# A decoder block whose attention, cross attention and experts run tile by tile

## What was changed

Scores, maxima, turned scores, exponentials and weighed values are split by tile: tile 0 (near) has its own smaller tiles of 256 keys in four steps of four heads, tile 1 eight steps of two heads. The maxima go in five groups (two of tile 0, three of tile 1) where there were four of both. Tile 0 then runs to the end of its cross attention while tile 1 is still in self attention, the nine expert steps of tile 0 are all ahead of those of tile 1, and the rest of tile 1's attention stands among tile 0's expert steps. ScalarE's table is loaded twice more (exponential and back) among the expert steps. Copies of the values, of the weighed values and of x4 out of PSUM move from ScalarE to VectorE. Expert steps run with three hidden buffers where there were four, and PE banks are dealt out anew. Some semaphores are merged.

```diff
-STEPS = [(0, 0), (1, 0)] + [(e + 2 * (1 - u), u) for e in range(SLICES - 2) for u in (0, 1)] + [(SLICES - 2, 1), (SLICES - 1, 1)]
-LEAD = 3
-HIDDEN_BANKS = (0, 6, 7, 1)
-DOWN_BANKS = ((2, 5), (3, 4))
+STEPS = [(e, u) for u in (0, 1) for e in range(SLICES)]
+LEAD = 2
+HIDDEN_BANKS = (4, 3, 1)
+DOWN_BANKS = ((5, 0), (2, 6))
...
+            def near_exponents(g):
+                if g >= 2:
+                    act.wait_ge(pv_done[0], g - 1)
+                act.wait_ge(st_ps[0], g + 1)
+                do(prob0[:, g % 2].rearrange("p r a w -> p r (a w)"), banks[:, 4:6, 0:2 * NEAR_WIDTH], ACT.Exp,
+                   scale=SCORE_SCALE).then_inc(exp_done[0], 1)
 
...
-            for n in range(4, NPAIR):
+            maxima(4)
+            for n in range(3, NPAIR - 1):
                 exponents(n)
-            act.wait_ge(attT_ps, 1)
...
+            def context_weights(u):
+                act.wait_ge(cs_sub, u + 1)
+                do(pc[u], pc[u], ACT.Exp).then_inc(cp_ready, 1)
                 for half in range(2):
                     act.wait_ge(cpT_ps, 2 * u + half + 1)
-                    do(pT[:, 2 * half:2 * half + 2, u * P:(u + 1) * P], tiles(bank[6 * u + half][:, 0:2 * P]),
+                    do(pT[:, 2 * half:2 * half + 2, u * P:(u + 1) * P], tiles(bank[(FIRST, SECOND)[half][u]][:, 0:2 * P]),
                        ACT.Copy).then_inc(cpT_sb, 1)
+
...
+            context_weights(0)
+            exponents(NPAIR - 1)
+            context_rows(0)
             act.preload_act_table(ACT.Silu)
...
             hidden(0)
             hidden(1)
-            act.wait_ge(x5T_ps, 2)
-            do(x5T[:, P:Q], bank[4][:, 0:P], ACT.Copy).then_inc(x5T_sb, 1)
+            gate_half(0)
             hidden(2)
-            gate_half(0)
             hidden(3)
             hidden(4)
+            act.preload_act_table(ACT.Exp)
+            context_weights(1)
+            act.preload_act_table(ACT.Silu)
+            hidden(5)
+            context_rows(1)
+            hidden(6)
+            turned_x5(1)
+            hidden(7)
+            hidden(8)
             gate_half(1)
-            for n in range(5, len(STEPS)):
+            for n in range(9, len(STEPS)):
                 hidden(n)
...
+            row_maxima(*range(6))
+            parts_of_maxima(0, lambda: row_maxima(6), lambda: row_maxima(7))
+            row_maxima(*range(8, 12))
+            parts_of_maxima(1, lambda: row_maxima(12), lambda: row_maxima(13))
+            row_maxima(14, 15)
+            parts_of_maxima(2, lambda: row_maxima(16), lambda: row_maxima(17))
+            live(0, POOL_QUADS)
+            row_maxima(18, 19)
+            values_of(0)
+            parts_of_maxima(3, lambda: row_maxima(20), nothing)
+            weighed(0)
+            row_maxima(21)
+            turned_weighed(0)
+            row_maxima(22)
+            self_stats(0)
+            row_maxima(23)
+            norm_apply(4, 0, (0,), residual, x4)
+            parts_of_maxima(4, nothing, nothing)
+            turned_x4(0)
+            context_scores(0)
+            live(1, 6)
             attended_rows(0)
+            live(1, 7)
+
             dve.wait_ge(res_ps[4], 1)
-            norm_stats(5, (0,), in_own_bank(2))
-            attended_rows(1)
-            norm_apply(5, 0, (0,), in_own_bank(2), x5)
-            dve.wait_ge(res_ps[4], 2)
-            norm_stats(5, (1,), in_own_bank(2))
+            norm_stats(5, (0,), residual)
+            values_of(1)
...
+            added(0)
             chosen(0)
-            added(0)
-            logits(1)
+            norm_apply(4, 1, (1,), residual, x4)
+            turned_x4(1)
             weights(0)
             added(1)
+            context_scores(1)
+            added(2)
+            added(3)
+            attended_rows(1)
+            added(4)
+            dve.wait_ge(res_ps[4], 2)
+            norm_stats(5, (1,), residual)
+            norm_apply(5, 1, (1,), residual, x5)
+            added(5)
+            logits(1)
             chosen(1)
-            added(2)
-            dve.wait_ge(x_ready[4], 2)
-            added(3)
+            added(6)
             weights(1)
-            for n in range(4, len(STEPS)):
+            added(7)
+            added(8)
+            dve.wait_ge(e_added, 9)
+            norm_stats(6, (0,), lambda t: total[:, t])
+            added(9)
+            norm_apply(6, 0, (0,), lambda t: total[:, t], x6)
...
+            def near_turned(g):
                 if g == 0:
                     pe.wait_ge(v_sb, 1)
-                elif g == 1:
+                else:
+                    pe.wait_ge(exp_done[0], g)
+                pe.wait_ge(appended, 32 * (g // 2 + 1))
+                for t in range(2):
+                    for i in range(2):
+                        for par in range(2):
+                            lo = i * NEAR_WIDTH + t * P
+                            last = mmul(bank[4 + par][:, lo:lo + P - t * OWN], stack_k[at(par, 3), 2 * g + i, t * P:(t + 1) * P],
+                                        stack_q[at(par, 3), 2 * g + i, t * OWN:P], start=True, stop=True)
+                last.then_inc(st_ps[0], 1)
+
...
+            def near_weigh(g):
+                hg, s = divmod(g, 2)
+                if g < POOL_QUADS:
+                    pe.wait_ge(live_pool[0], g + 1)
+                else:
+                    pe.wait_ge(live_dve[0], g + 1 - POOL_QUADS)
+                if g == 0:
                     pe.wait_ge(q_stacked, QUADS)
+                for t in range(2):
+                    for j in range(4):
+                        last = mmul(bank[VALUES][32 * j:32 * j + 32, hg * P + t * OWN:(hg + 1) * P], vpad[:, t, 4 * g + j],
+                                    prob0[:, g % 2, j % 2, j // 2, t * P:t * P + P - t * OWN],
+                                    start=s == 0 and t == 0, stop=s == 1 and t == 1)
+                last.then_inc(pv_done[0], 1)
 
...
+            keep_warm(1, 5)
+            scores(11)
+            near_turned(0)
+            scores(12)
+            near_turned(1)
+            scores(13)
+            keep_warm(1, 7)
+            maxima(1)
+            scores(14)
+            near_weigh(0)
+            scores(15)
+            near_weigh(1)
+            scores(16)
+            keep_warm(2, 7)
+            near_turned(2)
+            scores(17)
+            maxima(2)
+            near_turned(3)
+            near_weigh(2)
+            scores(18)
+            near_weigh(3)
+            scores(19)
+            scores(20)
...
+            pe.wait_ge(exp_done[0], 4)
+            turn_values(0)
+            scores(21)
+            maxima(3)
+            pe.wait_ge(kv_blk, 3)
+            turned_scores(1)
+            turn_weighed(0)
+            scores(22)
+            attended(0)
+            scores(23)
+            weigh(0)
+            turned_scores(2)
+            turned_scores(3)
+            turn_x4(0)
+            maxima(4)
+            score_context(0)
+            turned_scores(4)
+            weigh(1)
+            turned_scores(5)
+            pe.wait_ge(mT_sb, len(GROUPS))
+            keep_warm(2, 0)
+            turned_scores(6)
+            weigh(2)
+            keep_warm(2, 0)
             turn_weights(0)
+            turned_scores(7)
             weigh_context(0)
-            keep_warm(2, 0)
+            keep_warm(1, 4)
             turn_rows(0)
-            turn_weights(1)
+            weigh(3)
             project_context(0)
-            weigh_context(1)
-            keep_warm(3, 1)
-            turn_rows(1)
+            keep_warm(2, 4)
+            turn_values(1)
             turn_x5(0)
+            turn_weighed(1)
             pe.wait_ge(experts_loaded, 16 * 3)
             pe.wait_ge(x5T_sb, 1)
             expand(0)
+            gate(0)
+            attended(1)
+            expand(1)
+            down(0)
+            expand(2)
+            turn_x4(1)
+            down(1)
+            expand(3)
+            score_context(1)
+            down(2)
+            expand(4)
+            down(3)
+            expand(5)
+            down(4)
+            turn_weights(1)
+            expand(6)
+            weigh_context(1)
+            down(5)
+            expand(7)
+            turn_rows(1)
+            down(6)
             project_context(1)
-            gate(0)
-            expand(1)
-            pe.wait_ge(cpT_sb, 4)
-            expand(2)
+            expand(8)
             turn_x5(1)
-            down(0)
+            down(7)
+            pe.wait_ge(x5T_sb, 2)
             gate(1)
-            for n in range(LEAD, len(STEPS)):
+            for n in range(9, len(STEPS)):
                 expand(n)
-                down(n - LEAD + 1)
-            for n in range(len(STEPS) - LEAD + 1, len(STEPS)):
-                down(n)
+                down(n - 1)
+            down(len(STEPS) - 1)
```

More of the change, by code:

```diff
@@ L36 @@
 LATER = 7 * OWN
[L37 to L44, removed]
+NEAR_WIDTH = 3 * OWN
+KEY_BANKS = (7, 6, 7, 6, 7, 6, 7, 6)
+SCORE_BANKS = (3, 0, 2)
+VALUES = 1
```

(176 more changed lines are left out.)

400 lines of the change are left out of this document (132 added, 268 removed).

## The computation

```python
x = _layernorm(x + state_space_layer(x))
x = _layernorm(x + memory_layer(ctx, x))
x = _layernorm(x + ternary_ffn(x))
...
# self attention: 16 heads of 8, causal
scores = jnp.where(causal, einsum('bhqd,bhkd->bhqk', q, k) * hd ** (-0.5), -jnp.inf)
out = einsum('bhqk,bhkd->bhqd', softmax(scores), v)
x = _layernorm(x + out @ W_proj.T * 128 ** (-0.5))
# cross attention: 32 context tokens, masked
scores = jnp.where(mask == 0, -1e-09, Q @ K.T / sqrt(8))
x = _layernorm(x + (softmax(scores) @ V) @ wo.T + bo)
# experts: one shared and eight routed, every one computed, two weighted by the gate
shared = silu(x @ shared_w1.T) @ shared_w2.T
h = einsum('td,ehd->teh', x, experts_w1)
selected = einsum('ted,te->td', einsum('teh,edh->ted', silu(h), experts_w2), gates)
x = _layernorm(x + shared + selected)
```

## Where the time went without the edit

| | before |
|---|---|
| time, median of 3 runs | 161.28 us (158.96 to 161.63) |
| the profiled execution's own time | 160.26 us |
| its span, slowest core | 158.4 us (cores: 155.4 to 158.4) |
| PE busy | 138.9 us (88%) |
| DVE busy | 88.4 us (56%) |
| ACT busy | 75.9 us (48%) |
| POOL busy | 34.5 us (22%) |

### Its profile

How to read it: one execution, slowest core, us unless ns; L and a number is a source line. 1 busy time by engine, 2 the same in 40 slices (tenths; PEclk the granted TensorE clock), 3 DMA queues, 4 the chain that set the end, 5 groups by cost and what they waited for, 6 DMA issues and landing times.

```text
span 158.4 us, 3093 instructions; the slowest of 8 cores (155.4 to 158.4 us)
## 1 busy us (share of the span) xinstructions
PE 138.9 (88%) x1160; PEld 93.2 (59%) x1172; DVE 88.4 (56%) x305; ACT 75.9 (48%) x163; POOL 34.5 (22%) x53
## 2 busy tenths in 40 slices
PE   0399899999898899789999999998998999999970
PEld 0236446667573355464334355753566999999970
DVE  0055249965559997735997882535954652111251
ACT  3038875649601555365666588621372533333310
POOL 8100058015462000307402445002010000000011
PEclk9999999999999999999999999999999999999999
DMA  5299900029999900000000000000000000000000
GB/s 118 52 252 273 361 17 6 0 70 305 280 293 326 422 16 0 0 4 0 0 3 0 6 2 6 0 0 4 0 0 0 2 4 0 0 4 2 0 11 24
DMA packets 2873, 11.34 MB, mean 72 GB/s; under 512 B 473, under 2 KB 1321, under 8 KB 2346
## 3 DMA queue, kind: packets, MB, share of 16 engines
q1 hardware_dynamic: 2570, 10.88, 21.6%
q10 hardware_dynamic: 288, 0.26, 0.7%
HBM read 10.98 MB, written 0.13 MB: 70 GB/s over the span
## 4 chain that ended last, share of the span: by engine, by line
PE 57%; DVE 16%; DMA 10%; issue 6%; ACT 5%; POOL 2%; SPq 1%; POOLq 0%; DVEq 0%; ACTq 0%
PE bank L1545 10%; PE bank L1557 8%; DMA s_pack_ffn<-in_pack_ffn 6%; PE bank L1327 4%; DMA xT<-in_xT 3%; PE bank L1049 3%; PE bank L1293 3%; PE bank L1367 2%; PE bank L1388 2%; PE bank L1123 2%; PE bank L1305 2%; DVE hid_mem L853 2%; DVE x L716 2%; DVE stats L705 2%; PE bank L1125 2%
## 5 line engine op out<-in xcount | busy, mean ns | idle before, releaser
L405 POOL TENSOR_TENSOR rstd<-var,minus_half 128x2 f32<-128x2 f32 (+1 forms) x12 | 7.5, 624 | 73.4 <-DVE var L710 73.4
L457 ACT ACTIVATE level_mem<-bank 128x512 f32<-128x512 f32 (+2 forms) x30 | 12.7, 435 | 21.0 <-PE bank L1545 18.7
L1049 PE MATMUL bank<-warm 128*128 128x512 bf16 x77 | 20.3, 380 | 0.5 <-issue 0.3
L1545 PE MATMUL bank<-x5T,experts 128*128 128x128 f32 x144 | 19.1, 277 | 0.5 <-ACT x5T L457 0.5
L1557 PE MATMUL bank<-experts,level_mem 128*128 128x128 f32 x144 | 18.7, 275 | 0.0
L1545 PEld LDWEIGHTS bank<-x5T,experts 128*128 128x128 f32 x144 | 17.4, 192 | 0.6 <-issue 0.6
L900 DVE CUSTOM_DVE_ANT_0 level_mem<-bank,s_pack_sel 128x512 bf16<-128x512 f32 (+1 forms) x32 | 16.4, 553 | 2.4 <-PE bank L1327 2.3
L1557 PEld LDWEIGHTS bank<-experts,level_mem 128*128 128x128 f32 x144 | 17.4, 192 | 0.0
L1005 DVE SCALAR_TENSOR_TENSOR hq_mem<-bank,gates,hq_mem 128x128 f32<-128x128 f32 x16 | 5.6, 351 | 17.8 <-PE bank L1557 17.8
L1049 PEld LDWEIGHTS bank<-warm 128*128 128x128 bf16 x87 | 7.9, 98 | 8.2 <-issue 1.1
L1056 PE MATMUL bank<-xT,w_in 128*128 128x512 f32 x8 | 6.5, 989 | 6.5 <-DMA w_in<-in_w_in 6.5
(11 more groups left out here) (249 smaller groups left out, 267.9 us busy)
## 6 DMA issues: line engine op xcount, KB each, us to landing
experts<-in_w SPq DMA_DIRECT2D x3, 1536.0 KB, 18.5
s_pack_sel<-in_pack_sel SPq DMA_DIRECT2D x1, 1712.0 KB, 10.6
s_pack_ffn<-in_pack_ffn SPq DMA_DIRECT2D x1, 768.0 KB, 9.3
s_pack_cross<-in_pack_cross SPq DMA_DIRECT2D x1, 748.0 KB, 11.2
s_pack_lev<-in_pack_lev SPq DMA_DIRECT2D x1, 576.0 KB, 5.6
s_pack_mem<-in_pack_mem SPq DMA_DIRECT2D x1, 576.0 KB, 12.0
s_pack_out<-in_pack_out SPq DMA_DIRECT2D x1, 384.0 KB, 9.8
s_pack_bc<-in_pack_bc SPq DMA_DIRECT2D x1, 320.0 KB, 4.4
```

Source lines behind the costliest of these rows:

```text
L405: pool.tensor_tensor(rstd[:, k - 1, tt], var[:, k - 1, tt], minus_half[:, tt], ALU.pow).then_inc(rstd_ready[k - 1], 1)
L457: return nc.scalar.activation(out_, in_, func, **kw)
L1049: mmul(bank[free][:], warm[:, 0:P], warm[:], start=True, stop=True)
L1545: last = mmul(dst[:, c * P:(c + 1) * P], experts[:, e, c * P:(c + 1) * P], x5T[:, u * P:(u + 1) * P], start=True, stop=True)
```

## On the chip

The edit cost 14.9% of the run time.

The changed kernel takes 182.9 us (median of 4 runs, 181.8 to 184.0) against 160.1 us before (158.9 to 161.6): a ratio of 1.149, 95% interval 1.132 to 1.165. It is slower by 14.9%, where the prediction had it faster by 3%.

A forecast was written before the change was run, and what follows sets the result against it. PE's list was taken to set the end; 11.1 us of idle time and fillers, less 3.3 us of kept fillers and 2.8 us of costs, gave 161.28 - 5.0 = 156.3 us, range 152.0 to 161.0 us.

The forecast's parts named there:

- new costs: Against the gain: table loads 1.3 us, more and smaller matmuls and VectorE copies 0.8 us, a norm wait 0.7 us; 2.8 us.
- What bounds the kernel: From 120.4 to 154.0 us PE is busy 33.27 of 33.60 us on 18 expert steps; nothing there shrinks.
- Idle time and fillers: From 84.0 to 120.4 us PE has 2.5 us idle and 8.6 us fillers; at most 11.1 us could come back.
- 11 fillers kept: The new list keeps 11 fillers at about 0.30 us, so 3.3 us, leaving 7.8 us to gain.
- Two table loads: Two more ScalarE table loads, 1.3 us each, half expected to reach PE: 1.3 us.
- A wait of 0.7 us: PE waits shortly for tile 1's second norm ahead of its first expert step: 0.7 us.
- The way to the other side: In-order lists: first expand only 4 us earlier, PE stalls 8 us among expert steps, about 165 us; slower had chance 0.13.
- VectorE and ScalarE have room: In the expert stretch VectorE and ScalarE are busy only 11.83 and 11.52 us of 33.60.

## Looking back

### Why the prediction was wrong

The prediction took PE's idle time and fillers ahead of the first expand, 11.1 us, as room: it kept 3.3 us of fillers, took off 2.8 us for new costs, and came to 5.0 us faster. The kernel became 22.8 us slower. Main cause: a tile by itself goes through the end of self attention and cross attention in little less time than with the other tile beside it (from the fourth norm, the layer norm behind self attention, to the first expand tile 0 took 14.9 us with half of tile 1's self attention left out, at least 12.6 us of them its own steps, against 14.2 us before), so the change put two such chains in series, one ahead of the experts and one among them; and the new waits were left without fillers, so TensorE's clock was halved for 20 to 40 us ahead of the first expand. With 53 fillers put into the waits the kernel took 174.1 instead of 182.9 us: 8.8 us came back with the clock. With tile 1's cross attention left out as well it took 163.9 us, another 10.2 us less (12.0 us if each is measured against the kernel before that ran beside it): by the trace 8.0 us of the expert stretch (first expand to last down) where the clock held, and on the other cores also the falls of the clock in it. The kernel before took 160.1 us; what is left against it is by the traces 1.7 us ahead of the first expand and 3.3 us among the experts, where two waits of 1.31 and 1.59 us remain; about 0.6 us were gained behind the last down.

Point by point:

- *What bounds the kernel: PE's list, and nothing in the 18 expert steps shrinks.* Right for the steps: an expand or a down takes 0.89 us in both orders at full clock. But the stretch from the first expand to the last down grew from 33.3 to 44.6 us where the clock held, as tile 1's cross attention moved in: 6.15 us of waits, and so about 5 us of PE's own work, which the kernel before did ahead of the experts.
- *Idle time and fillers are what the change can give back.* This is the step that failed, and the sum hung on it. The idle time was the latency of a chain through PE, VectorE, ScalarE and GpSimd: 14.2 us from tile 0's fourth norm to the first expand, with tile 1's steps beside it. In the new order, with the fillers, it took 17.2 us, and 14.9 us when half of tile 1's self attention was left out as well. The 12.6 us of its own steps in these are an estimate from the trace: 14.9 us less the 2.3 us in which fillers and steps of tile 1 stand in the chain. Tile 0 also came to its fourth norm only 1.2 us sooner, 33.4 us after the first stacked key (the first matmul that stacks self attention's keys) where it was 34.6 us; why not sooner is open. So the first expand, which was to come earlier, stood 50.5 us after the first stacked key with the clock held and 48.1 us with that work left out, against 48.8 us before. Nothing came free ahead of the experts.
- *11 fillers kept, about 0.30 us each.* About the number was right (10 in the trace), the meaning was missed: a filler was counted as time lost, and it is what keeps the clock. Ahead of the fall PE was busy 2.10 of 4.00 us (80 to 84 us, core 5 of the changed kernel). The kernel before without 33 of its fillers took 166.8 us instead of 158.8 us in the same comparison. No term of the sum, and no bound of the range, had the clock in it.
- *Two table loads, of which 1.3 us reach PE.* Near in size on PE: without them (tile 1's attention weights copied, not exponentiated) the expert stretch of the kernel with 53 fillers was 1.0 us shorter where the clock held. Its time fell by 2.6 us.
- *A wait of 0.7 us for tile 1's second norm ahead of its experts.* Far too small. The trace of the kernel with fillers shows six waits of PE among the experts, 6.15 us in all. Tile 0's nine steps are 18 times 0.89 = 16.0 us of PE; tile 1's chain, from its fourth norm to its own first expand on core 3 of that kernel, took 146.3 - 122.7 = 23.6 us. The cover was shorter than what it was to cover.
- *The way to the other side: in-order lists stall PE 8 us among the steps, about 165 us.* Right in kind and near in size for the stalls (6.15 us), but it still had the first expand 4 us earlier and left out the clock, so its time was 18 us short.
- *VectorE and ScalarE have room.* By busy time they had, 11.83 and 11.52 of 33.60 us in the old order, but PE waited for them all the same, for the results of steps in series. Moving VectorE's gate work and a norm to other places of its list moved a wait and took one away (on the core whose clock held the stretch was 1.0 us shorter), and left the time at 173.9 us.

On the clock, the Trainium skill, "TensorE: Matmul & The Clock Gate", section "What's actually happening", has the sentence "the default state is throttled, and activity releases the throttle." The traces agree: 0.50 granted from about 83 to 120 us on core 5 of the changed kernel, where PE waited, and 1.00 on every core from 78 to 124 us with fillers in the waits. On the table loads, the Trainium skill's "ScalarE: Activation LUTs", section "What ACT_TABLE_LOAD costs", gives about 1283 ns for the load itself and about 1380 ns of drain for a switch to another set. The rows show 1283 ns here too, but no such drain behind it: in the changed kernel ScalarE starts its next instruction at 145.21 us, 1.30 us after the load started at 143.91 us.

What stays open: how much of the fillers' own time lies in the 174.1 us; and how the saving of 2.6 us without the table loads splits between shorter waits (1.0 us on cores whose clock held) and fewer falls of the clock in the expert stretch.

### What to carry to other kernels

Idle time on a busy engine is only room if it is the wait of one piece of work for another. If it is the latency of a chain, splitting the work in two runs the chain twice, and the second run needs as much cover as its own length: here 23.6 us against 16.0 us of steps to cover it. Measure that length for one part before counting on half of it. And when waits move, move the fillers with them: here bare waits cost 8.8 us in the new order and 8.0 us in the old one.

### What the runs showed of the hardware

VectorE operations on 8 elements a partition took seven times their usual length while GpSimd worked. From VectorE's and GpSimd's timelines of the changed kernel, core 5:

```profile
92.70 0.17 DVE L938 CAST sparts<-srest 128x8 bf16<-128x8 f32 x1
...
94.52 1.20 DVE L943 TENSOR_TENSOR sparts<-srest,sparts 128x8 bf16<-128x8 f32 x1
```

```profile
94.44 1.26 POOL L451 TENSOR_TENSOR hid_mem<-hid_mem,s_pack_sel 128x512 int32<-128x512 int32 x1 [6.03 <-ACT hid_mem L469]
```

The operation at 94.52 us ends at 95.72 us, just after GpSimd's at 95.70 us, and PE's wait of 2.00 us ahead of 95.86 us ends with it. The Trainium skill, "GPSIMD Engine Reference", section "1. Specifications", says that GpSimd's interfaces to SBUF are shared with VectorE and contended by instructions with two SBUF inputs. This one has two, and the trace agrees, with 1.20 us where the same line took 0.16 us undisturbed at 79.45 us. A cast with one input took 1.23 us as well, at 85.86 us, beside another such operation of GpSimd. The change made GpSimd's single operations on tile 0's masked diagonals longer (1.26 us, where the longest on a diagonal before took 1.00 us), and set them beside the small steps on which the next row maxima wait.
